# Four layers of a vision tower: scores between transposes and outputs, scaling on GpSimd, shared chunks ahead of the search, layer ends and the scan's block boundary

## The chip, the cores and the metric

The kernel runs on one core of one Trainium2 chip, in float32. The metric is the device time of one execution in microseconds (us). Engines are named as in the profile: PE is TensorE (matmuls and transposes; PEld are its weight loads), DVE is VectorE, ACT is ScalarE, POOL is GpSimd, SP is SyncE, which here only sends DMAs. Line numbers are those of the kernel before.

## The reference, cut to what matters

2048 tokens (32 images of 64 patches) of 192 features pass a tokenizer and four layers, each an attention part and a feed-forward part, both with a layer norm in front and a residual behind:

```python
h = tok(x)
h = h + attn0(ln(h)); h = h + moe0(ln(h))   # softmax attention, 12 heads of 16; 8 experts, top 2, gelu
h = h + attn1(ln(h)); h = h + moe1(ln(h))   # rotary, causal, 12 heads of 64; 16 experts that choose 256 tokens each, and a shared one
h = h + attn2(ln(h)); h = h + ffn2(ln(h))   # Nystrom attention, 64 landmarks, 6 iterations of an inverse
h = h + mamba3(ln(h)); h = h + moe3(ln(h))  # two directions, 16 states; 8 experts, top 1
```

Attention sequences are the 64 patches of an image. In the second layer's experts `topk(sigmoid(x @ gate).T, 256)` picks the tokens, `y[ids] += out * score` collects them, and `silu(x Ws_g) * (x Ws_u) @ Ws_d` is added for every token. In the third attention `out = (kernel_1 @ inv(kernel_2)) @ (kernel_3 @ v)`. The scan is, for each of 384 channels and 16 states,

```python
h = dA_t * h + dBu_t;  y = sum_n(h[n] * C_t[n]) + u * D;  y = y * silu(z)
```

## The kernel before, in words

The residual `R.h` lies in SBUF as 16 tiles of 128 tokens by 192 features. The program (L2850 on) runs one phase after the other. A phase (L53) is a block in which each engine has a program of its own; at its end every engine drains and meets the others (L58, L61). Within a phase the order on each engine is that in which the instructions are written, and semaphores (`s.name`, counted up with `then_inc`, waited for with `wait_ge`) order engines against one another. `normalise` (L259) starts each part with `stats(g)` on VectorE over four groups of four tiles of `R.h`.

*Attention.* `attend` (L540) works through 16 tiles of 128 tokens, two images by twelve heads. Per tile TensorE computes `scores(t)` (L612); VectorE makes the softmax's arguments (`probs`: L687 and L688 in the first layer; L693, L695, L697, L698 in the second, with the mask); ScalarE takes the exponential (L746); VectorE sums and inverts (`norm`: L705, L708); `scaled` (L592) multiplies by the inverse; TensorE transposes the result (`turn`, L625), ScalarE copies the transposes to `pt` (L756), and TensorE multiplies by V (`apply`, L643), whose results ScalarE copies out (L767, L773; `s.oT`). With `keep` given (the third layer) `square` (L650, L659) takes the place of `apply`: two groups of matmuls, and `sums` (L715, L718) and `outs` (L723) on VectorE behind them. In the two layers without `keep` scaling is GpSimd's, in the third VectorE's; there GpSimd copies V into `pt` per tile. TensorE's order is three tiles of scores, then for each t `scores(t+3)`, `turn(t)`, `apply(t)` or `square(t)`. After the third attention's tiles the phase `nw` computes the inverse.

*Experts.* Each layer with experts has a router, a `dispatch` (L1507; `choose`, L1692, in the second layer), `expert_blocks` (L1331) and `add_rows` (L1662). Dispatch writes the normalised tokens to `xd` and zeros to `yd`, both in HBM. `expert_blocks` gathers rows of `xd` by indirect DMA, and adds each block's results to rows of `yd` by indirect DMAs on GpSimd's queue. `add_rows`, a phase by itself, loads `yd` and adds it to `R.h`. At the very end a phase `out` stores `R.h`.

*Choose.* A threshold for each of 16 experts is found bit by bit in 30 steps: VectorE compares and counts, TensorE sums the counts over partitions (`pn`, L1824), VectorE decides (L1886). In each step TensorE also does a half chunk of the shared expert (`shared_up`, L1803: 12 chunks, 24 halves), or from step 24 two tiles of `shared_down`; four tiles of it stand behind the transposes that follow the search. The weights are the last that SyncE sends for at the start, and the scores come in the right layout through a store and a load (`sg`).

*Scan.* `mamba_scan` (L2200 on) works through 8 blocks (two directions by four blocks of 512 tokens) of 16 states by 3 groups of 128 channels. For state n and group c: TensorE spreads B over the partitions (`rows`, L2328: `ms_w`), VectorE multiplies by dt*u (L2484) and scans (L2490), ScalarE makes dA (L2427), GpSimd multiplies by C (L2290), and TensorE adds the product into the PSUM bank `py[c]` through an identity (L2362). The 16 states are the steps n of a block. In the free parts of the steps the next block's input is prepared through one PSUM bank, `early`: `product_in` (6), `convolve` (3), `product_x`, `product_dt` (3), each emptied by ScalarE before the next. At `ACT_SILU` = 9 ScalarE does two silus (L2387, L2388). The first block's preparation stands before the loop. At each block's start three D matmuls (L2344) open the banks `py`, once VectorE has read the last block's results (L2498, `s.out`).

## Time and profile before

| | |
|---|---|
| median of 3 runs | 3379.44 us (3373.45 to 3382.59) |
| profiled execution | 3387.39 us, span 3385.5 us, granted clock 0.851 |
| PE busy | 2708.0 us, 80% of the span |
| DVE busy | 1770.4 us, 52% |
| ACT busy | 1054.8 us, 31% |
| POOL busy | 1199.0 us, 35% |
| DMA | 179.37 MB, mean 53 GB/s |

The shares are means over some forty phases with different limits. The stages in the span: first attention's tiles 189 to 276 us, its experts 350 to 643; second attention's tiles 793 to 920, choose 970 to 1166, experts 1167 to 1443; third attention's tiles 1518 to 1662, inverse 1664 to 1957; scan 2196 to 3070; last experts 3158 to 3378. The clock column is the granted TensorE clock, 1.00 being 2.4 GHz and 0.50 being 1.2 GHz.

### The profile page before, as it was taken

Reading aid. Unit: us, or ns where it says so; the run is one execution under the profiler, and the core shown is the slowest. Engines: PE = TensorE matmul, PEld = TensorE weight load, DVE = VectorE, ACT = ScalarE, POOL = GpSimd, SP = SyncE. Lnnn points to the kernel's source line nnn. Section 1 sums busy time; section 2 is a strip of 40 time slices with the busy share of each in tenths; the row PEclk is TensorE's granted clock in tenths of the full one; section 3 lists DMA queues with packets and bytes.
Section 4 is the critical chain, followed back from the end, with each engine's and each line's share of the span. In section 5 each row is a group of like instructions: output and inputs, shape, how many; then the busy total and the mean of one; then the engine's idle time right before and its main releaser. Section 6 shows DMA issues by size and latency. Waiting matters only on the chain. (4 is left out here: it accounts for less than half of the span.)

```text
span 3385.5 us, 63652 instructions
## 1 busy us (share of the span) xinstructions
PE 2708.0 (80%) x24406; PEld 1886.5 (56%) x24406; DVE 1770.4 (52%) x3358; ACT 1054.8 (31%) x1765; POOL 1199.0 (35%) x986
## 2 busy tenths in 40 slices
PE   5776699597689699777799979678888778866596
PEld 5465699445655599644699958323333223313595
DVE  6353200275523722127677721329889889896222
ACT  2332144202411021122233322135454555543121
POOL 3011255260202033200266610006656556663153
PEclk9866799797775599886799988869999999998698
DMA  5000466300010155400000030001111111110364
GB/s 138 12 2 6 120 165 166 83 0 3 10 56 0 49 128 149 101 10 2 2 5 4 5 94 1 17 18 46 41 42 42 38 40 47 41 44 12 97 163 117
DMA packets 91338, 179.37 MB, mean 53 GB/s; under 512 B 15366, under 2 KB 55323, under 8 KB 87675
## 3 DMA queue, kind: packets, MB, share of 16 engines
q1 hardware_dynamic: 69610, 154.18, 16.6%
q0 software_dynamic: 21504, 22.03, 3.5%
q8 instruction: 162, 2.65, 0.3%
q14 instruction: 62, 0.50, 0.0%
HBM read 152.83 MB, written 23.35 MB: 52 GB/s over the span
## 5 line engine op out<-in xcount | busy, mean ns | idle before, releaser
L2290 POOL TENSOR_TENSOR ms_H<-ms_H,ms_Cs 128x512 f32<-128x512 f32 x384 | 487.9, 1299 | 379.9 <-DVE ms_H L2490 379.9
L2362 PE MATMUL ms_y<-ms_H,ident 128*128 128x512 f32 x768 | 407.2, 644 | 101.7 <-POOL ms_H L2290 91.8
L2427 ACT ACTIVATE ms_dA<-ms_dt,ms_A 128x504 f32<-128x504 f32 x384 | 266.1, 710 | 220.2 <-DVE ms_H L2490 216.6
L2362 PEld LDWEIGHTS ms_y<-ms_H,ident 128*128 128x128 f32 x768 | 135.7, 196 | 353.7 <-POOL ms_H L2290 281.4
L2490 DVE TENSOR_TENSOR_SCAN ms_H<-ms_dA,ms_x 128x512 f32<-128x512 f32 x256 | 297.3, 1203 | 16.0 <-ACT ms_dA L2427 15.8
L1189 POOL TENSOR_TENSOR nw_T<-nw_N,nw_i 128x384 f32<-128x384 f32 x192 | 188.8, 1016 | 99.9 <-DVE nw_N L1303 93.4
L2484 DVE TENSOR_TENSOR ms_x<-ms_w,ms_du 128x512 f32<-128x512 f32 x256 | 163.8, 686 | 49.7 <-PE ms_w L2328 47.9
L1436 PE MATMUL f1e_u<-f1e_xT,f1e_wu 96*128 96x256 f32 x768 | 170.8, 383 | 0.9 <-ACT f1e_xT L1462 0.9
L1436 PEld LDWEIGHTS f1e_u<-f1e_xT,f1e_wu 96*128 96x128 f32 x768 | 147.0, 192 | 21.0 <-issue 1.3
L2490 DVE TENSOR_TENSOR_SCAN ms_H<-ms_dA,ms_w 128x512 f32<-128x512 f32 x128 | 152.9, 1195 | 0.0
L1262 ACT ACTIVATE nw_Q<-nw_p 128x384 f32<-128x384 f32 x192 | 94.3, 491 | 187.3 <-PE nw_p L1208 187.3
L1208 PE MATMUL nw_p<-nw_T,nw_Q 64*64 64x64 f32 x4608 | 145.0, 218 | 6.8 <-DVE nw_T L1298 4.1
L1208 PE MATMUL nw_p<-nw_N 64*64 64x64 f32 x4608 | 144.7, 219 | 2.9 <-DVE nw_N L1292 2.9
L1208 PEld LDWEIGHTS nw_p<-nw_T,nw_Q 64*64 64x64 f32 x4608 | 139.5, 135 | 9.1 <-DVE nw_T L1298 5.1
L1208 PEld LDWEIGHTS nw_p<-nw_N 64*64 64x64 f32 x4608 | 140.7, 136 | 3.1 <-DVE nw_N L1292 3.1
L1503 DVE TENSOR_SCALAR f0e_ob<-f0e_d,f_score 128x192 f32<-128x192 f32 x48 | 17.8, 413 | 226.7 <-PE f0e_d L1446 226.7
L1436 PE MATMUL f0e_u<-f0e_xT,f0e_wu 96*128 96x256 f32 x576 | 131.8, 386 | 0.9 <-ACT f0e_xT L1462 0.9
L1298 DVE SCALAR_TENSOR_TENSOR nw_T<-nw_p,nw_T 128x384 f32<-128x384 f32 x192 | 105.1, 556 | 46.8 <-ACT nw_Q L1262 29.7
L1436 PEld LDWEIGHTS f0e_u<-f0e_xT,f0e_wu 96*128 96x128 f32 x576 | 111.1, 194 | 16.0 <-issue 1.3
L1436 PE MATMUL f3e_u<-f3e_xT,f3e_wu 96*128 96x256 f32 x512 | 115.8, 385 | 0.9 <-ACT f3e_xT L1462 0.9
L1303 DVE SCALAR_TENSOR_TENSOR nw_N<-nw_N,nw_p 128x384 f32<-128x384 f32 x192 | 102.4, 551 | 26.4 <-PE nw_p L1208 14.1
L1493 DVE TENSOR_TENSOR f1e_hT<-f1e_u,f1e_sg 128x256 f32<-128x256 f32 x96 | 40.8, 425 | 143.6 <-ACT f1e_sg L1473 143.6
(489 smaller groups left out, 5133.8 us busy)
## 6 DMA issues: line engine op xcount, KB each, us to landing
ms_Cs<-ms_C SPq DMA_DIRECT2D x128, 256.0 KB, 3.3
f1e_wu<-in_f_up SPq DMA_DIRECT2D x16, 1152.0 KB, 7.5
f0e_wu<-in_f_up SPq DMA_DIRECT2D x24, 576.0 KB, 4.0
f0e_wd<-in_f_down SPq DMA_DIRECT2D x24, 576.0 KB, 5.5
f3e_wu<-in_f_up SPq DMA_DIRECT2D x16, 768.0 KB, 5.6
f1e_wd<-in_f_down SPq DMA_DIRECT2D x16, 576.0 KB, 8.6
tok_xt<-in_x SPq DMA_DIRECT2D x16, 480.0 KB, 4.2
f3e_wd<-in_f_down SPq DMA_DIRECT2D x16, 384.0 KB, 6.0
```

The source lines that it names most:

```text
L1189: nc.gpsimd.tensor_tensor(T[c][:, HS * h:HS * h + HS], N[c][g % 2][:, HS * h:HS * h + HS], i15[:].unsqueeze(1).broadcast_to([P, HS, SEQ]), ...
L1208: last = nc.tensor.matmul(ps[c][at, h, o:o + SEQ], A[at, sl], B[at, sl], start=True, stop=True, skip_group_check=True)
L1262: nc.scalar.activation(part(Q[c], h), full(c, h), ACT.Copy, scale=1.0 / 28).then_inc(s.q, 1)
L1298: nc.vector.scalar_tensor_tensor(part(T[c], h), full(c, h), -1.0 / 49, part(T[c], h), ALU.mult, ALU.add).then_inc(s.y, 1)
L1303: nc.vector.scalar_tensor_tensor(part(N[c][g % 2], h), part(N[c][g % 2], h), 3.25, full(c, h), ALU.mult, ALU.add).then_inc(s.n, 1)
L1436: last = nc.tensor.matmul(up_ps[k][:, h * ROWS:(h + 1) * ROWS], wu[:, u, c, h * F + f * P:h * F + (f + 1) * P], xT[:, u, c], start=(c == 0 ...
L1493: nc.vector.tensor_tensor(hT[:, u, f], up_ps[k][:, ROWS:2 * ROWS], sg[:, k], ALU.mult).then_inc(s.hid, 1)
L2290: nc.gpsimd.tensor_tensor(H[:, q % RD], H[:, q % RD], Cs[:, n % RC], ALU.mult).then_inc(s.hc, 1)
L2362: nc.tensor.matmul(py[c][:], R.ident[:], H[:, (n * DC + c) % RD], start=False, stop=(n == NS - 1)).then_inc(s.yy, 1)
L2427: nc.scalar.activation(seqs(dA[:, q % RA])[:, :, 1:], seqs(dts[:, b, c])[:, :, 1:], ACT.Exp, scale=A[:, c, n:n + 1]).then_inc(s.ea, 1)
L2484: nc.vector.tensor_tensor(term(n, c), bc[n % 2][:], du[:, c], ALU.mult).then_inc(s.bu, 1)
L2490: nc.vector.tensor_tensor_scan(H[:, q % RD], dA[:, q % RA], term(n, c), 0.0, ALU.mult, ALU.add).then_inc(s.hh, 1)
```

## The change

- *attend*: four tiles of scores go up front, then the order is `turn(t)`, `scores(t+4)`, `apply(t)`, with `keep` `turn(t)`, `square(t)`, `scores(t+4)`. With `keep`, `scaled` goes from VectorE to GpSimd, ahead of the tile's copy of V; VectorE does `norm(t)` ahead of `sums(t-1)`.
- *Layer ends*: `yd` starts as a copy of `R.h` in place of zeros. When GpSimd has seen its last scatter land it counts `s.sum` up, and SyncE loads `yd` into `R.h` in four parts that the next normalise waits for one by one (`R.back`). In the last layer SyncE copies `yd` to the output, HBM to HBM. `add_rows` and the last `out` phase go. Dispatch's memset of zeros shrinks from 128x3072 to 128x384, that of choose goes; its copy of `R.h` waits for all 16 tiles of the shared expert.
- *choose*: four half chunks run before step 0, each step does the half chunk four further on, and all tiles of `shared_down` are done in the loop.
- *Scan*: the first block's preparation uses several PSUM banks in place of `early` alone. The D matmuls leave the block's start and are accumulated in steps 9, 11 and 15; the first y matmul of a block opens its bank and waits for `s.out`. The two silus are split: the second goes to step 12.

```diff
                 def stats(g):
+                    if R.due:
+                        dve.wait_ge(R.back[g], R.due)
...
                     sp.dma_start(tri[:], causal).then_inc(s.tri, 16)
+            def scaled(eng, t):
...
                     nc.gpsimd.memset(w[:].rearrange("p t n -> p (t n)"), 0.0).then_inc(s.z, 1)
                     for t in range(TILES):
+                        pool.wait_ge(s.rc, t + 1)
+                        scaled(nc.gpsimd, t).then_inc(s.pn, 1)
                         if t >= 1:
...
-                for t in range(3):
+                for t in range(4):
                     scores(t)
                 for t in range(TILES):
-                    if t + 3 < TILES:
-                        scores(t + 3)
                     turn(t)
                     if keep is None:
+                        if t + 4 < TILES:
+                            scores(t + 4)
                         apply(t)
                     else:
                         square(t)
+                        if t + 4 < TILES:
+                            scores(t + 4)
...
                         dve.wait_ge(s.pn, t - 1)
                     nc.vector.reciprocal(rc[:, t % 2], sm[:]).then_inc(s.rc, 1)
-                    if keep is not None:
-                        dve.wait_ge(s.rc, t + 1)
-                        scaled(nc.vector, t).then_inc(s.pn, 1)
...
                     if t + 2 < TILES:
                         probs(t + 2)
+                    norm(t)
                     if keep is not None and t >= 1:
                         sums(t - 1)
-                    norm(t)
-                    if keep is not None and t >= 1:
                         outs(t - 1)
                 if keep is not None:
...
                         sp.dma_start(bi[:, u], bias[bass.ds(e, 1)].rearrange("a p f -> (a p) f")).then_inc(sw[u], 16)
                     sp.dma_start(wd[:, u], down[bass.ds(e, 1)].rearrange("a p f d -> (a p) f d")).then_inc(sw[u], 16)
+                sp.wait_ge(s.sum, 1)
+                if out is None:
+                    for g in range(TILES // 4):
+                        sp.dma_start(R.h[:, 4 * g:4 * g + 4], dst[g * BLK:(g + 1) * BLK].rearrange("(t p) d -> p t d", p=P)).then_inc(R.back[g], 16)
+                    R.due += 16
+                else:
+                    sp.dma_start(out.rearrange("(p t) d -> p (t d)", p=P), dst[0:TOK].rearrange("(p t) d -> p (t d)", p=P)).then_inc(s.out, 16)
...
                                                      ob[:, j % 2, q], None, compute_op=ALU.add).then_inc(sst[j % 2], 16)
                 pool.wait_ge(sst[(NBLK - 1) % 2], 32 * ((NBLK - 1) // 2 + 1))
+                nc.gpsimd.sem_inc(s.sum, 1)
...
         put = m.sb("put", [P, N, 2, C])
-        zero = m.sb("zero", [P, TILES, D])
...
+                sp.dma_start(yd[0:TOK].rearrange("(t p) d -> p t d", p=P), R.h[:]).then_inc(s.x, 16)
                 sp.wait_ge(s.z, 1)
-                sp.dma_start(yd[0:TOK].rearrange("(t p) d -> p t d", p=P), zero[:]).then_inc(s.x, 16)
-                sp.dma_start(xd[TOK:TOK + ROWS].rearrange("(q p) d -> p q d", p=P), zero[:, 0:RT]).then_inc(s.x, 16)
-                sp.dma_start(yd[TOK:TOK + ROWS].rearrange("(q p) d -> p q d", p=P), zero[:, 0:RT]).then_inc(s.x, 16)
+                sp.dma_start(xd[TOK:TOK + ROWS].rearrange("(q p) d -> p q d", p=P), zero[:]).then_inc(s.x, 16)
+                sp.dma_start(yd[TOK:TOK + ROWS].rearrange("(q p) d -> p q d", p=P), zero[:]).then_inc(s.x, 16)
...
-                sp.dma_start(yd.rearrange("(t p) d -> p t d", p=P), zero[:]).then_inc(s.x, 16)
                 sp.dma_start(tok[:], I["f1_tok"]).then_inc(s.tk, 16)
                 sp.dma_start(io[:], I["f1_io"]).then_inc(s.tk, 16)
+                sp.wait_ge(s.acc, TILES)
+                sp.dma_start(yd.rearrange("(t p) d -> p t d", p=P), R.h[:]).then_inc(s.x, 16)
                 sp.wait_ge(s.x, 32)
             @block.gpsimd
             def _(pool):
                 nc.gpsimd.memset(one[:], 1.0)
                 nc.gpsimd.memset(thr[:], 0).then_inc(s.io, 1)
-                nc.gpsimd.memset(zero[:], 0.0).then_inc(s.z, 1)
...
                 pe.wait_ge(s.ws, 32)
+                AHEAD = 4
+                for k in range(AHEAD):
+                    shared_up(k // 2, k % 2)
                 for i in range(BITS):
                     pe.wait_ge(s.cnt, i + 1)
                     nc.tensor.matmul(pn[:, 0:1], same[:], cnt[:, 0:1], start=True, stop=True).then_inc(s.tot, 1)
-                    if i < 2 * CHUNKS:
-                        shared_up(i // 2, i % 2)
+                    k = i + AHEAD
+                    if k < 2 * CHUNKS:
+                        shared_up(k // 2, k % 2)
                     else:
-                        for t in range(2 * (i - 2 * CHUNKS), 2 * (i - 2 * CHUNKS) + 2):
+                        t = 2 * (k - 2 * CHUNKS)
+                        for t in range(t, min(t + 2, TILES)):
                             shared_down(t)
                 pe.wait_ge(s.n, 1)
...
                     last = nc.tensor.transpose(pt[:, (2 + h) * P:(3 + h) * P], sg[:, h * P:(h + 1) * P], R.ident[:])
                 last.then_inc(s.tt, 1)
-                for t in range(2 * (BITS - 2 * CHUNKS), TILES):
-                    shared_down(t)
...
 PE_X, PE_DT = 10, 12
+PE_D = (9, 11, 15)
...
+        first_in = [py[0], py[1], py[2], xx[0], xx[1], bc[1]]
+        first_conv = [early, py[0], py[1]]
...
-                def product_in(j, g):
-                    pe.wait_ge(s.free, j * USES + (g + 1))
+                def product_in(j, g, bank=early):
+                    if bank is early:
+                        pe.wait_ge(s.free, j * USES + (g + 1))
                     for c in range(KC):
-                        last = nc.tensor.matmul(early[:], win[:, c, g * P:(g + 1) * P], at(xp, j)[:, c],
...
                     last.then_inc(s.full, 1)
-                def convolve(j, c):
-                    pe.wait_ge(s.free, j * USES + (CONV + c + 1))
+                def convolve(j, c, bank=early, after=CONV):
+                    pe.wait_ge(s.free, j * USES + (after + c + 1))
...
                 for c in range(DC):
-                    product_dt(0, c)
+                    product_dt(0, c, first_dt[c])
                 pe.wait_ge(s.bcp, 1)
                 rows(0, 0, 0)
                 for i, b, last_block in each(pe):
...
@@ -2357,10 +2361,16 @@
                                 product_x(i + 1, 1 - b)
                             elif PE_DT <= n < PE_DT + DC:
                                 product_dt(i + 1, n - PE_DT)
+                        if n == 0:
+                            pe.wait_ge(s.out, i * DC + 1)
+                        if n in PE_D:
+                            c = PE_D.index(n)
+                            nc.tensor.matmul(py[c][:], diag[:, c, 4], us[:, b, c], start=False, stop=False)
                         for c in range(DC):
                             pe.wait_ge(s.hc, i * ST + (n * DC + c + 1) + RC * DC)
                             nc.tensor.matmul(py[c][:], R.ident[:], H[:, (n * DC + c) % RD],
-                                             start=False, stop=(n == NS - 1)).then_inc(s.yy, 1)
+                                             start=(n == 0), stop=(n == NS - 1)).then_inc(s.yy, 1)
...
-                def store_dt(j, b, c):
+                def store_dt(j, b, c, bank=early):
                     act.wait_ge(s.full, j * USES + (DTS + c + 1))
-                    nc.scalar.activation(dts[:, b, c], early[:], ACT.Identity, bias=db[:, c:c + 1]).then_inc(s.free, 1)
+                    nc.scalar.activation(dts[:, b, c], bank[:], ACT.Identity, bias=db[:, c:c + 1]).then_inc(s.free, 1)
                     act.wait_ge(s.free, j * USES + (DTS + c + 2))
...
                                 store_conv(i + 1, 1 - b, n - ACT_CONV)
                             if n == ACT_SILU:
-                                silus(i + 1, 1 - b)
+                                silu_u(i + 1, 1 - b)
+                            if n == ACT_Z:
+                                silu_z(i + 1)
```

## Rows read from the trace of the kernel before

**Rows 1.** Windows: stretch, length, busy time (records) per engine, clock, DMA share, GB/s.

```profile
190.00:276.00 86.00, 62.07 (x1584) 51.36 (x1584) 48.01 (x64) 41.25 (x64) 23.51 (x16) 0.55 0.01 2
790.00:895.00 105.00, 73.27 (x2205) 65.38 (x2201) 75.65 (x93) 47.77 (x77) 19.14 (x13) 0.79 0.02 4
840.00:850.00 10.00, 6.04 (x199) 5.29 (x190) 8.05 (x11) 5.93 (x10) 2.95 (x2) 1.00 0.02 4
980.00:985.00 5.00, 1.92 (x5) 0.29 (x3) 0.00 (x0) 2.46 (x3) 0.00 (x0) 0.99 0.21 26
985.00:990.00 5.00, 1.83 (x4) 1.27 (x5) 1.02 (x5) 0.00 (x0) 0.00 (x0) 0.50 0.78 244
1030.00:1035.00 5.00, 5.00 (x10) 2.42 (x10) 1.07 (x6) 0.37 (x1) 0.00 (x0) 0.50 0.00 0
1515.00:1665.00 150.00, 104.85 (x1745) 69.53 (x1743) 99.05 (x136) 31.60 (x49) 12.00 (x19) 0.67 0.01 2
2203.00:2230.00 27.00, 22.69 (x25) 7.08 (x25) 2.71 (x14) 3.59 (x6) 0.00 (x0) 0.50 0.00 0
2600.00:2700.00 100.00, 81.59 (x175) 31.25 (x175) 89.91 (x102) 53.33 (x74) 59.33 (x47) 0.93 0.15 43
```

**Rows 2.** Timeline, first attention: start, duration, engine, line; in brackets idle before.

```profile
215.07 0.98 ACT L773 ACTIVATE a_aT<-a0a_X 64x384 f32<-64x384 f32 x2 [1.62 <-PE a0a_X L643]
216.08 0.84 ACT L746 ACTIVATE xn<-xn 128x768 f32<-128x768 f32 x1
216.08 1.54 PE L625 MATMUL a0a_T<-ident,xn 128*128 128x128 f32 x6
217.66 0.81 ACT L756 ACTIVATE a0a_pt<-a0a_T 128x768 f32<-128x768 f32 x1 [0.74 <-PE a0a_T L625]
218.52 1.50 PE L643 MATMUL a0a_X<-a0a_pt,a_V 64*32 64x64 f32 x48 [0.90 <-ACT a0a_pt L756]
```

**Rows 3.** Second attention: L693 over all tiles, then the timeline of one tile.

```profile
L693 DVE SCALAR_TENSOR_TENSOR xn<-a1a_S,a1a_tri x16: 895/958/959, 796.7 to 891.5; 128x768 f32<-128x768 f32 x16
838.58 1.72 PE L612 MATMUL a1a_S<-a1k_K,a_Q 32*64 32x64 f32 x96
840.50 1.47 POOL L592 TENSOR_TENSOR xn<-xn,a1a_rc 128x768 f32<-128x768 f32 x1 [7.80 <-DVE a1a_rc L708]
842.02 0.87 PE L625 MATMUL a1a_T<-ident,xn 128*128 128x128 f32 x6 [1.72 <-POOL xn L592]
```

**Rows 4.** Third attention: costliest groups (idle before, its releaser), then L723 over all tiles.

```profile
L625 PE MATMUL a2a_T<-ident,xn 128*128 128x128 f32 x96 | 17.6, 332 | 19.2 <-DVE xn L592 19.2
L723 DVE TENSOR_TENSOR a_M<-a2a_X,a2a_rd x16: 949/950/958, 1539.2 to 1661.8; 128x768 f32<-128x768 f32 x16
```

**Rows 5.** Timeline of the search on VectorE, a slow and a fast step.

```profile
1077.19 0.22 DVE L1886 TENSOR_SCALAR f1r_bit<-f1r_pn,f1r_pwf 128x1 int32<-128x1 f32 x1 [2.25 <-PE f1r_pn L1824]
1093.92 0.22 DVE L1886 TENSOR_SCALAR f1r_bit<-f1r_pn,f1r_pwf 128x1 int32<-128x1 f32 x1 [0.58 <-PE f1r_pn L1824]
```

**Rows 6.** End of the first layer's experts: the drain, then the timeline.

```profile
L58 POOLq DRAIN  x3: 34/40/4877, 626.7 to 643.9; - x3
632.27 0.38 SPq L1669 DMA_DIRECT2D f0a_y<-f_y  x1
644.00 1.14 DVE L295 BATCH_NORM_STATS2 na_st<-h 128x6 f32<-128x192 f32 x4 [0.70 <-PEq L61]
```

**Rows 7.** A projection of the first layer, then the timeline between two blocks.

```profile
L430 PE MATMUL a0p_p<-xnT,a0p_w x96: 592/592/1219, 122.1 to 166.0; 96*128 96x512 f32 x96
2373.16 5.01 PE L2344 MATMUL ms_y<-ms_u,ms_diag 128*128 128x512 f32 x6 [7.75 <-DVE m_yg L2498]
2378.51 0.70 DVE L2484 TENSOR_TENSOR ms_x<-ms_w,ms_du 128x512 f32<-128x512 f32 x1 [5.41 <-PE ms_w L2328]
```

**Rows 8.** Timeline of the scan at the second silu.

```profile
2426.57 1.47 ACT L2388 ACTIVATE m_yg<-m_yg  x1
2430.20 1.22 DVE L2490 TENSOR_TENSOR_SCAN ms_H<-ms_dA,ms_x 128x512 f32<-128x512 f32 x1 [2.24 <-ACT ms_dA L2427]
```

More of the change, by code:

```diff
@@ L1368, in expert_blocks @@
         with phase(nc, tag, "w0", "w1", "x0", "x1", "tr", "xt", "up", "gate", "hid", "down", "ev",
-                   "st0", "st1", "stored", "ro") as (block, s):
+                   "st0", "st1", "stored", "ro", "sum", "out") as (block, s):
             sx, sw, sst = (s.x0, s.x1), (s.w0, s.w1), (s.st0, s.st1)
@@ L1659, in _ @@
                 nc.vector.tensor_copy(score[:], po[:, C:2 * C])
-def add_rows(nc, R, tag, yd):
-    with Mem(nc, tag) as m:
-        y = m.sb("y", [P, TILES, D])
-        with phase(nc, tag, "y") as (block, s):
-            @block.sync
-            def _(sp):
-                sp.dma_start(y[:], yd[0:TOK].rearrange("(t p) d -> p t d", p=P)).then_inc(s.y, 16)
-            @block.vector
-            def _(dve):
-                dve.wait_ge(s.y, 16)
-                nc.vector.tensor_tensor(R.h[:], R.h[:], y[:], ALU.add)
 def ffn1(nc, R, I):
@@ L2319, in product_x, with product_dt @@
                     last.then_inc(s.full, 1)
-                def product_dt(j, c):
-                    pe.wait_ge(s.free, j * USES + (DTS + c + 1))
-                    nc.tensor.matmul(early[:], dw[dtr, c * P:(c + 1) * P], rest[dtr, :], start=True, stop=True).then_inc(s.full, 1)
+                def product_dt(j, c, bank=early):
+                    if bank is early:
+                        pe.wait_ge(s.free, j * USES + (DTS + c + 1))
+                    nc.tensor.matmul(bank[:], dw[dtr, c * P:(c + 1) * P], rest[dtr, :], start=True, stop=True).then_inc(s.full, 1)
                 def rows(i, n, b):
@@ L2341, in _ @@
                 for i, b, last_block in each(pe):
-                    pe.wait_ge(s.out, i * DC + 1)
-                    for c in range(DC):
-                        nc.tensor.matmul(py[c][:], diag[:, c, 4], us[:, b, c], start=True, stop=False)
                     for n in range(NS):
@@ L2858, in program @@
         R.xnT = st.enter_context(nc.sbuf_tensor("xnT", [KP, KC, TOK], F32))
+        R.back = [nc.alloc_semaphore(f"back{g}") for g in range(TILES // 4)]
+        R.due = 0
+        R.out = out
         constants(nc, R)
@@ L2880, in _ @@
             def _(sp):
+                if R.due:
+                    for back in R.back:
+                        sp.wait_ge(back, R.due)
                 sp.dma_start(out.rearrange("(t p) d -> p t d", p=P), R.h[:]).then_inc(s.d, 16)
```

49 lines of the change are left out of this document (26 added, 23 removed).

## Prediction

> **What bounds the kernel now.** I read the page's sections 1 and 2 first. TensorE is busy for 80% of the span, VectorE for 52%, and the granted clock swings between five tenths and full, so the kernel is a string of stages, each with its own bound. I then took each stage that the diff touches by itself: busy time and granted clock of short stretches, the timeline over one period, and the first and last start of a line that occurs once per tile.
>
> The first attention's period is 5.02 us (ScalarE's copy of the transposed tile starts at 217.66, and the one before it at 212.64). TensorE does the scores, transposes for 1.54, idles 0.90 for that copy of 0.81, and does the outputs for 1.50, with the clock at 0.55 [rows 1, 2]. The second takes (891.5 - 796.7)/15 = 6.3 us a tile, and 6.40 over the last eleven intervals, from 821.11. Its 1.72 of scores stands in front of the transposes of a tile whose scaling GpSimd has just ended: TensorE comes free at 840.30, and goes on at 842.02, when the 1.47 on GpSimd is over; the clock is 0.79 over the stage, 1.00 here [rows 1, 3]. The third takes (1661.8 - 1539.2)/15 = 8.17 us a tile, with 19.2 us of idle TensorE before its transposes, all put down to VectorE's scaling, at clock 0.67 [rows 1, 4].
>
> The shared expert's search has 30 dependent steps. At 1030 it is bound by TensorE at 0.50 of the clock, the 1.2 GHz level, VectorE idle for 2.25 before each decision; at 1093.92 it idles 0.58 [rows 1, 5]. Between 985 and 990 the clock stands at 0.50, and at 0.99 just before [rows 1].
>
> At each layer end GpSimd drains for 4.9 to 5.3 us, then a load and an add run alone, and the next layer's statistics start at 644.00, 17.3 us after the drain began [rows 6]. In the scan VectorE is the bound: busy 89.91 of 100 us, TensorE 81.59 at clock 0.93 [rows 1]. Its largest gap in a block is 5.41 before L2484, because the row matmuls are queued behind six D matmuls of 5.01 that wait 7.75 for the output products on VectorE [rows 7].
>
> **The change part by part.** The sum is made against the profiled execution, 3387.4 us, which lies 8.0 above the median of 3379.4. All savings are differences inside the span, so I take them off the median.
>
> *First attention: 11.* Scores go where the idle 0.90 is, so TensorE's own work (scores 1.14, transposes and outputs about 1.44 each without their pipelined ends, 4.02 at half clock) no longer contains a wait. The ring that is left is ScalarE's: outputs' copies 0.98, exponential 0.84, transposed copy 0.81, about 0.17 in all between engines, then 1.44 to 1.50 of outputs [rows 2]: 4.25 at half clock, 3.7 at full. VectorE's tile is 0.96 + 0.96 + 0.94 + 0.23 = 3.1, a floor under that. I take 4.0, in the middle, since an idle stretch of each tile goes and the clock may rise; so 11 tiles by 1.0, and 2.4 for the first scores issued earlier less 2 for the outputs of one more tile at the end. Bounds: 4.25 each gives 8 less what starts late, so 4; 3.5 gives 16.
>
> *Second attention: 7.* The two-tile ring of scores 1.72, VectorE 4.0 and 1.2, scaling 1.47, transposes 0.87, copy 0.90 and outputs 1.67 loses the front tile's scores; it was 11.97 and becomes about 9.4 for two. But a wait that the scores covered comes up: transposes of t+1 now stand straight behind outputs of t and need ScalarE's copies of 0.98, of the size of the first loop's [rows 2], about 1.15 with the signal. The period is then 5.45 at full clock, and 7.9 at half. The stage's clock of 0.79 [rows 1] lies between, nearer to full after the first tiles; I take 5.9: 0.5 by 11, plus 3.7 from the start less 2 at the end. Bounds: 6.5 gives -4, 5.3 gives 13.
>
> *Third attention: 16.* TensorE's chain per tile is transposes 0.87 to 1.54, idle 0.90, L650 2.2 to 2.9, outputs 1.36 to 1.88, scores 0.83 to 1.22: 6.1 at full, 8.1 at half clock. VectorE loses 0.96 and sums to 5.3. GpSimd takes 1.47, with its tile copy behind it, as it does for the second loop [rows 3]. The 19.2/16 = 1.2 of idle goes [rows 4], which alone would be 7.0 a tile: 7.1 by 15 gives 16. Bounds: 5 if half clock holds, 30 at full clock throughout. VectorE's operations of 0.95 and 0.96 run at those times beside GpSimd's 1.47 at 840.50 [rows 3], so I charge nothing for the neighbour. The Trainium skill (SBUF — State Buffer, "Who interferes with whom") has VectorE's second port pair shared with GpSimd under an exclusive lock, so that a two-source VectorE operation and GpSimd's scaling block each other; by that rule up to 1.47 by 16, or 23, would be added and this part would lose 7; the rows do not show such a lengthening in the second attention.
>
> *Search: 38.* Four half chunks run before the first step. The sigmoids end near 982, the weights were sent for at about 972 and need 5.0, so these matmuls fill what is now idle, 982.6 to 989.4 (16 by 0.427). So the engine goes from logits at clock 0.99 straight to work, and does not stand idle ahead of the clock's fall [rows 1]. A step is then VectorE's chain, 2.17 against 3.84 (the spacing of the six fast last steps, and of the 24 before). 20 steps by 2.2, 8 by 2.5 with outputs, 2 by 2.1, end the last decision at about 1056 and not at 1096: 38 with the four last outputs, which stood behind the transposes. If the clock stays at half as now, the same matmuls are issued in the same time: 0, between -2 and 5.
>
> *Layer ends: 38.* The copy to h is issued as GpSimd's drain begins: the add (3.36), a phase's end and the load (from 632.27 to 639.95 is 7.7 us for 1.5 MB) lie behind that drain now. The statistics go from 644.00 to about 632.9: 11.1, and 11.0 at the second layer, whose drain is 5.27 [rows 6]. In the last one 3361.0 to 3385.1 becomes a copy of memory to memory; the load's 7.4 us is the nearest row (3366.99 to 3374.40), taken as 7.5 to 9: end at 3370, 15.2 (12 to 16). Zeros: GpSimd's memset of 2.66, beside which VectorE's cast took 2.52, shrinks to an eighth; 1.0 together (0 to 3). The copy h to yd takes the place of the zeros' copy in the queue, of equal size. Cover gone (the loads wait behind the drain) costs 15 over three places.
>
> *Scan: 66.* Prologue: product_in waits 0.69 after each 3.78 for a bank that ScalarE is emptying, at the half level [rows 1]. With six banks TensorE runs like the projection, 96 records in 43.9 us or 0.457 each [rows 7]. The 24 input and 24 convolution records take 11 each at that rate, and 2 more for a start at half clock: 24, against 42.3 now (2203.1 to 2245.4). That is 18, and 0.9 more in the step projection: 19 (1 to 22; 1 if only the waits of 0.69 and 0.78 count and half clock stays). Boundaries: L2484's 5.41 goes seven times, 5.41 to 5.8 each, but the D matmuls (0.86 each at full clock) then stand in steps 9, 11 and 15, in which TensorE has 5.12 of time and no other product: 37 (30 to 40) [rows 7]. Split silus: at 2426.57 the 1.47 of the second silu stands before the exponentials that VectorE waits 2.24 for; it moves to step 12, where ScalarE idles: 1.47 by 7 = 10 (4 to 20) [rows 8]. One more pair of table loads of 1.28 a block goes into ScalarE's idle of 5 us; uncovered that is -9.
>
> Sum: 11 + 7 + 16 + 38 + 38 + 66 = 176. From 3379.4 that is **3203 us**, and the profiled execution 3211.
>
> **The rivals.**
> (1) *The search stays at the half level.* For it: the clock fell there at 985 in an idle stretch of 7 us, and small gaps stay in every step. Against it: at 1.00 in the second attention TensorE was busy only 6.04 of 10 us [rows 1], and the last six steps ran fast. Time 3203 + 38 = 3241. The Trainium skill (TensorE: Matmul & The Clock Gate, "A second HAM failure mode: psum-queue depth-cycling") says that frequent small idles between groups make the clock swing between its levels; by that rule the search is no better than now and the time 3241; the row at 840 speaks against it, the one at 1030 for it.
> (2) *The attentions give nothing:* ScalarE's ring at 4.9 in the first, the new 1.15 wait at half clock in the second, VectorE late in the third. 3203 + 34 = 3237. For it, the small margins of each ring; against it, the idle times that the rows name.
> (3) *The other side: the scan becomes TensorE's.* A block of 101.8 us holds 101.8 by 0.816 by 0.93 = 77 us of TensorE work at full clock [rows 1]. At granted clock c a block takes 77/c. With the rest won, the change is lost from (176 - 57)/8 = 15 us over the present 101.8, c = 0.66. At c = 0.60 it is 128 a block: 3203 + 8 by (128 - 94.5) = 3471. For it: the new D matmuls go where TensorE rested between products. Against it: the present clock of 0.93, and a boundary pause of 7.75 that ends.
> (4) *The loads do not pass the drain:* 3203 + 15 = 3218, inside the range.
>
> **How the numbers follow.** The sum 0.74, (4) 0.04, (1) 0.10, (2) 0.09, (3) 0.03. The scan's bounds (35 to 82) and the search's are the widest; together with (1) and (2), 3165 to 3250. What this kernel's measurement can tell from no change is 0.3%, 10 us. Faster 0.96, within 0.3% 0.01, slower 0.03 by (3).
>
> **What would show it.** L693 spaced by 5.9, L723 by 7.1, L756 of the first attention by 4.0. Granted clock near 1.00 from 990 to 1050 and the last L1886 near 1030 in the changed span (the first attention and layer end come off). Statistics 6 to 7 us after GpSimd's last scatter. L2484's idle group near 10 in place of 47.9, and a scan block of 94 to 95. The forecast is wrong if the clock of the search is 0.5, or if blocks stay above 100.

## The result

The changed kernel takes 3167.81 us (median of 4 runs, 3164.95 to 3169.99), the kernel before 3381.02 us beside it; the ratio is 0.9365, with a 95% interval of 0.935 to 0.938. That is 213 us gained, where the forecast was 176 (3203 us, range 3165 to 3250): inside the range, 3 us from its end. The profiled execution has a span of 3167.8 us at a granted clock of 0.89, against 3385.5 us at 0.851.

From the page of the changed kernel, the busy times and the granted clock in 40 slices:

```profile
PE 2595.8 (82%) x24406; PEld 1828.7 (58%) x24406; DVE 1741.6 (55%) x3339; ACT 1072.0 (34%) x1779; POOL 1212.7 (38%) x1001
PEclk9888699898979599988999988879998889998699
```

TensorE did the same 24406 instructions in 112 us less of busy time: it was not given less to do, it was run at a higher clock. Which stages these are is seen in the windows of the changed kernel; columns as in [rows 1]:

```profile
189.00:260.00 71.00, 42.97 (x1632) 35.79 (x1632) 48.07 (x64) 43.24 (x65) 23.54 (x16) 0.88 0.01 3
766.00:879.00 113.00, 77.99 (x2400) 69.63 (x2400) 78.61 (x96) 58.69 (x97) 23.55 (x16) 0.82 0.02 4
945.00:1020.00 75.00, 69.62 (x252) 38.92 (x252) 33.00 (x153) 19.84 (x42) 24.62 (x28) 1.00 0.13 39
1430.00:1527.00 97.00, 71.23 (x1696) 49.59 (x1696) 79.70 (x112) 31.46 (x49) 33.40 (x33) 0.90 0.01 2
2063.00:2100.00 37.00, 25.82 (x54) 10.74 (x54) 3.03 (x15) 12.36 (x17) 3.18 (x2) 0.86 0.10 22
2300.00:2400.00 100.00, 85.70 (x183) 33.15 (x183) 96.67 (x107) 59.80 (x82) 64.08 (x50) 0.92 0.16 44
```

In this order they are the first attention (clock 0.88, was 0.55), the second (0.82; 0.76 over the same tiles before), the search (1.00, was 0.50), the third attention (0.90, was 0.66 over its tiles), the first block's preparation in the scan, and a stretch inside the scan, where VectorE is now busy 96.67 of 100 us (was 89.91) and TensorE's clock is as before. The clocks of before in brackets are those of the same stages; [rows 1] has 0.55 and 0.67 over nearly the same stretches of the first and third.

The lengths of the stages, first to last instruction of each in the two traces, in us, beside the terms of the forecast:

| stage | before | after | gained | forecast |
|---|---|---|---|---|
| first attention | 88.0 | 70.7 | 17.3 | 11 |
| second attention | 123.1 | 113.0 | 10.1 | 7 |
| choose, with the search | 196.1 | 154.6 | 41.5 | 38 |
| third attention | 144.0 | 97.3 | 46.7 | 16 |
| layer ends and zeros | | | 41 | 38 |
| scan | 874.1 | 807.8 | 66.3 | 66 |
| inverse, not touched | 295.2 | 297.3 | -2.1 | 0 |

The layer ends are the stretches that begin with the experts' last operation, GpSimd's issue of the last scatter. They went from 19.5 to 7.8 us up to the next statistics, from 32.5 to 21.3 for the second, with the norm that follows, and from 26.7 to 9.9 at the end; 1.4 came from the dispatches. The table adds up to the 218 us between the two spans but for 3 us of small differences.

**The attentions.** Timeline of the changed kernel in the first attention, then one row of the second:

```profile
240.35 0.81 ACT L759 ACTIVATE a0a_pt<-a0a_T 128x768 f32<-128x768 f32 x1
241.22 0.88 PE L647 MATMUL a0a_X<-a0a_pt,a_V 64*32 64x64 f32 x48 [1.24 <-ACT a0a_pt L759]
846.28 0.85 PE L629 MATMUL a1a_T<-ident,xn 128*128 128x128 f32 x6 [1.16 <-ACT a_Q L770]
```

The copy of the transposed tile now starts every 3.68 us (240.35, 244.03; 5.02 before, [rows 2]). TensorE's idle before the outputs has not gone, it is 1.24: it sits in ScalarE's ring. In the second, TensorE waits 1.16 before its transposes for ScalarE's copies (L770), the wait that the forecast expected to come up; L702 is 5.40 apart at full clock.

The third attention, VectorE's last line per tile over all tiles, and TensorE's transposes with the idle time before them, answering to [rows 4]:

```profile
L727 DVE TENSOR_TENSOR a_M<-a2a_X,a2a_rd x16: 957/958/959, 1450.1 to 1526.2; 128x768 f32<-128x768 f32 x16
L629 PE MATMUL a2a_T<-ident,xn 128*128 128x128 f32 x96 | 14.6, 291 | 3.9 <-POOL xn L584 3.6 <-DVE a2a_dn L719 0.2
```

(1526.2 - 1450.1)/15 = 5.07 us a tile, where it was 8.17. TensorE idles 3.9 us before its transposes in place of 19.2.

**The search** at 961.48, answering to [rows 5]: VectorE waits 0.58 in 28 of the 30 steps. The first 21 decisions are 2.17 us apart; of the last nine intervals four are 2.17, four 2.55 and one 3.23, in the steps with `shared_down` tiles.

```profile
961.48 0.22 DVE L1884 TENSOR_SCALAR f1r_bit<-f1r_pn,f1r_pwf 128x1 int32<-128x1 f32 x1 [0.58 <-PE f1r_pn L1822]
```

**Layer end and scan.** GpSimd's drain, the four loads and the first statistics, answering to [rows 6]; and VectorE's first product and first scan of a state in the scan, over the whole stage (busy, mean ns, then idle before):

```profile
L58 POOLq DRAIN  x2: 40/2457/4874, 609.9 to 615.5; - x2
609.83 2.04 SPq L1392 DMA_DIRECT2D h<-f_y  x4
615.56 2.18 DVE L297 BATCH_NORM_STATS2 na_st<-h 128x6 f32<-128x192 f32 x8 [11.95 <-PEq L61]
```

```profile
L2499 DVE TENSOR_TENSOR ms_x<-ms_w,ms_du 128x512 f32<-128x512 f32 x256 | 163.9, 686 | 14.1 <-PE ms_w L2334 12.2 <-DVE ms_du L2487 1.4
L2505 DVE TENSOR_TENSOR_SCAN ms_H<-ms_dA,ms_x 128x512 f32<-128x512 f32 x256 | 296.9, 1200 | 6.4 <-ACT ms_dA L2440 6.1
2311.95 5.05 PE L2372 MATMUL ms_y<-ms_H,ident 128*128 128x512 f32 x6 [5.88 <-DVE m_yg L2513]
```

The loads are issued at 609.83 as the drain begins at 609.9, and the statistics start at 615.56, 0.8 behind its end. In the scan VectorE's idle for `ms_w` is 12.2 us, and was 47.9. The last row is TensorE's first y matmuls of a block, which now carry the wait for the outputs that the D matmuls had [rows 7].

### The profile page after: what moved, and what is told of

Its sections match the earlier page's. It is cut to its first block and busy times, and to the rows that moved or that the text cites. A ratio compares the mean times of both kernels' runs of the same rounds, so it can differ in the third digit from the quotient of the medians.

```text
span 3167.8 us, 63588 instructions
## 1 busy us (share of the span) xinstructions
PE 2595.8 (82%) x24406; PEld 1828.7 (58%) x24406; DVE 1741.6 (55%) x3339; ACT 1072.0 (34%) x1779; POOL 1212.7 (38%) x1001
## 5 line engine op out<-in xcount | busy, mean ns | idle before, releaser
L2372 PE MATMUL ms_y<-ms_H,ident 128*128 128x512 f32 x768 | 420.9, 668 | 111.3 <-POOL ms_H L2295 68.3
L2372 PEld LDWEIGHTS ms_y<-ms_H,ident 128*128 128x128 f32 x768 | 143.5, 204 | 366.0 <-POOL ms_H L2295 263.0
L2499 DVE TENSOR_TENSOR ms_x<-ms_w,ms_du 128x512 f32<-128x512 f32 x256 | 163.9, 686 | 14.1 <-PE ms_w L2334 12.2
```

The lines of the kernel that those rows point to most:

```text
L2372: nc.tensor.matmul(py[c][:], R.ident[:], H[:, (n * DC + c) % RD], start=(n == 0), stop=(n == NS - 1)).then_inc(s.yy, 1)
L2499: nc.vector.tensor_tensor(term(n, c), bc[n % 2][:], du[:, c], ALU.mult).then_inc(s.bu, 1)
```

## The experiments

All are the changed kernel with one part undone or changed. Each was timed in three rounds (the last in five) beside the kernel before, 3378 to 3380 us in all of them. Stages that a run leaves alone vary by some us too (see the last section), so what an edit is worth is taken from the length of its stage.

**Nothing ahead of the search.**

```diff
-                AHEAD = 4
+                AHEAD = 0
...
+                for t in range(2 * (BITS + AHEAD - 2 * CHUNKS), TILES):
+                    shared_down(t)
```

> The changed kernel with no half chunk ahead of the search; each step does its own, and the last four tiles of the shared expert stand behind the transposes again. Theory A (the clock is kept by the work that starts at once): TensorE idles about 7 us before the first step, the granted clock falls to 0.50 and the steps take 3.84 as before the change; first to last decision 107 us in place of 65.6, whole time about 3168 + 38 = 3206. Rival B (the lead takes the chunks off the steps' chain, the clock is not the point): steps stay near 2.2 at full clock, the search ends at most 7 us later, whole time 3171 to 3176.

Measured: 3207.65 us, ratio 0.949 (0.9455 to 0.9525), choose 196.0 us. A window over the search, the first step and a later one:

```profile
930.00:1040.00 110.00, 102.71 (x168) 46.93 (x167) 26.08 (x127) 16.81 (x30) 15.18 (x12) 0.53 0.09 25
943.78 0.56 PE L1822 MATMUL f1r_pn<-f1r_cnt,f1r_same 128*128 128x1 f32 x2 [6.24 <-DVE f1r_junk L1882]
959.83 0.22 DVE L1886 TENSOR_SCALAR f1r_bit<-f1r_pn,f1r_pwf 128x1 int32<-128x1 f32 x1 [2.25 <-PE f1r_pn L1822]
```

The clock is 0.53, TensorE had stood idle 6.24 before the first step, and VectorE idles 2.25 again. Inside the steps TensorE hardly rests and the clock is at the half level all the same:

```profile
944.00:1042.00 98.00, 96.95 (x161) 47.31 (x162) 25.59 (x125) 13.59 (x26) 15.78 (x13) 0.50 0.04 12
```

Theory A.

**Matmuls that nobody reads in the place of the half chunks.**

```diff
-                AHEAD = 4
+                AHEAD = 0
+                pe.wait_ge(s.sg, NB)
+                for k in range(8):
+                    nc.tensor.matmul(pt[:], wsu[:, 0, 0:P], R.xnT[:, 0, 0:BLK], start=True, stop=True)
...
```

> As the kernel without half chunks ahead, but TensorE does eight matmuls of 512 columns into a bank that nothing reads, where the half chunks ahead were. Leaves the output as it is. Theory A (it is the clock): the steps run at 2.2 at full clock although no real work was moved, and the whole time is 3168 to 3178, the last tiles of the shared expert being the difference. Rival B (it is the moved work): the steps take 3.84 and the time is about 3206.

Measured: 3172.33 us, ratio 0.9381 (0.9349 to 0.9414), choose 154.7 us (154.6 in the changed kernel). Window over the search, and the added matmuls:

```profile
935.00:1015.00 80.00, 77.75 (x258) 38.99 (x256) 32.77 (x154) 20.03 (x40) 22.16 (x24) 1.00 0.09 26
939.99 7.10 PE L1820 MATMUL f1r_pt<-xnT,f1r_wsu 96*128 96x512 f32 x16 [0.77 <-ACT f1r_sc L1864]
```

Clock 1.00 to the end of the search. The idle before TensorE's first work after the logits is 0.77 in place of 6.24. No chunk was moved forward, and the whole of the 41.4 us (196.0 less 154.6) is there. Theory A. So the lead of four half chunks is worth nothing as moved work; what it does is to keep TensorE from standing idle there.

**The old order in the first two attentions** (three tiles up front, `scores(t+3)` ahead of `turn(t)`).

> The changed kernel with the old order of TensorE in the first two attentions. Theory A: first attention 88 us in place of 71 at clock 0.55, second 123 in place of 113: 27 us longer, whole time 3195. Rival B (the clock in these stages comes from what ran before them, not from the order): first attention's clock stays over 0.8 and its loss is 10 or less, whole time 3180 to 3185.

Measured: 3186.09 us, ratio 0.9438 (0.9418 to 0.9459). The first attention takes 87.1 us at clock 0.59:

```profile
187.00:275.00 88.00, 61.66 (x1632) 50.95 (x1632) 48.21 (x64) 43.29 (x65) 23.52 (x16) 0.59 0.01 2
```

The second takes 119.5. The order is the cause in both: 16.4 us in the first and 6 to 10 in the second, which took 109.8 to 113.5 in the kernels in which nothing of it was changed. Theory A, though the medians are 18 apart and not 27; choose, which this run leaves alone, took 151.4 in it and 154.4 to 154.7 in most others.

**The third attention, one edit at a time.** Four runs. First its scaling back on VectorE:

```diff
-                        pool.wait_ge(s.rc, t + 1)
-                        scaled(nc.gpsimd, t).then_inc(s.pn, 1)
...
+                    if keep is not None:
+                        dve.wait_ge(s.rc, t + 1)
+                        scaled(nc.vector, t).then_inc(s.pn, 1)
```

> The changed kernel with the third attention's scaling back on VectorE, the new order of TensorE kept. Theory A (after the reorder VectorE is the bound at 5.2 a tile, and the order brought the clock back): VectorE sums to 5.3 + 0.96, so 6.2 a tile, 16 us longer, whole time 3183, clock in the stage about 0.85. Rival B (taking the scaling off VectorE is what brought the clock back): the stage falls to the 8.2 a tile and clock 0.67 of before, 46 us longer, whole time 3214.

Measured: 3176.78 us, ratio 0.9393 (0.9361 to 0.9426); the stage takes 109.1 us, 12 longer, at clock 0.86. Theory A in its number, 4 us less than expected for the stage; its reason, that TensorE's order brought the clock back, falls with the next run.

Then TensorE's order as before the change, in this stage alone:

> The changed kernel with the third attention's TensorE order as before the change (three tiles of scores up front, then scores, transposes, square), the scaling on GpSimd kept. Theory A (the order brings most of it): period 7 to 8, clock below 0.75, 25 to 45 us longer, whole time 3193 to 3213. Rival B (GpSimd's scaling brings most): period under 6, whole time 3168 to 3180.

Measured: 3167.82 us, ratio 0.9369 (0.9336 to 0.9402); the stage takes 97.2 us, as without the edit. TensorE's order does nothing here. The number is Rival B's, but its reason, that the scaling brings most, does not agree with the run before: the scaling is worth 12 of 46.7. One edit was left, VectorE's norm of a tile ahead of the sums of the one before:

```diff
+                    if keep is not None and t >= 1:
+                        sums(t - 1)
                     norm(t)
                     if keep is not None and t >= 1:
-                        sums(t - 1)
                         outs(t - 1)
```

> The changed kernel with VectorE's order in the third attention as before the change: the sums of tile t-1 ahead of the norm of tile t; TensorE's new order and GpSimd's scaling stay. Theory A (the gain of the stage comes from the norm's new place, which takes the square of t-1 and its sums off the ring that ends in the transposes of t): the ring is transposes 0.87, copy 0.90, half sums 1.56, sums 1.19, norm 1.2, scaling 1.47 = 7.2 at full clock and 9 at half; the stage takes 115 to 140 us in place of 97, the clock falls under 0.8, whole time 3185 to 3210. Rival B (any one of the three edits is enough): the stage stays under 100, whole time within 5 us of 3168.

Measured: 3224.26 us, ratio 0.9543 (0.9513 to 0.9572); the stage takes 158.5 us at clock 0.65. That is 61 longer than with the norm's new place, beyond Theory A's 18 to 43, and 14 longer than before the change. Theory A's mechanism, with a size beyond its range. The timeline of this kernel shows the ring:

```profile
1482.59 0.96 DVE L719 TENSOR_REDUCE a2a_dn<-a2a_T 128x12 f32<-128x768 f32 x1 [3.99 <-PE a2a_T L654]
1483.85 0.95 DVE L712 TENSOR_REDUCE a2a_sm<-xn 128x12 f32<-128x768 f32 x1
1485.14 1.47 POOL L584 TENSOR_TENSOR xn<-xn,a2a_rc 128x768 f32<-128x768 f32 x1 [7.37 <-DVE a2a_rc L715]
1486.67 0.87 PE L629 MATMUL a2a_T<-ident,xn 128*128 128x128 f32 x6 [1.34 <-POOL xn L584]
1488.44 2.93 PE L654 MATMUL a2a_T<-xn,a2q_half 128*128 128x384 f32 x4 [0.90 <-ACT a2a_pt L760]
```

TensorE's half sums end near 1482.55; then VectorE does the sums of that tile (0.96 and 0.23), then only the norm of the next (0.95 and 0.23), then GpSimd scales (1.47), and TensorE, which has idled, transposes (0.87), waits for the copy (0.90) and does the half sums (2.93, at the half level). 2.5 + 1.5 + 0.9 + 0.9 + 2.9 = 8.8, and the next L719 starts 8.82 after the first (over the stage `outs` are 8.8 or 9.5 apart, 9.15 in the mean). With the scaling of 0.96 on VectorE in place of 1.47 the same ring would be 8.3, near the 8.17 of before; that is an estimate.

Last, both other edits undone and the norm's place kept:

> The changed kernel with both other edits of the third attention undone (old order of TensorE, scaling on VectorE), the norm ahead of the sums kept. Theory A: VectorE bounds the stage at 6.0 to 6.2 a tile, 109 us as with the scaling alone undone, whole time 3177 to 3180. Rival B (one of the two others was needed): 8 a tile, 140 us, 3210.

Measured: 3174.6 us, ratio 0.9396 (0.9366 to 0.9427); the stage takes 109.1 us at 0.86, to the tenth what it took with the scaling alone undone. Theory A. The sum of the stage is settled: the norm's place 34.9 (144.0 to 109.1), GpSimd's scaling 11.8 on top of that, and TensorE's order 0. With the norm in its old place the two other edits together make the stage 14 longer than before (144.0 to 158.5). No run separates the two there; the 0.5 that the scaling adds to the ring makes some 8 of the 14, by estimate.

**The D matmuls at the start of a block.**

```diff
+                    pe.wait_ge(s.out, i * DC + 1)
+                    for c in range(DC):
+                        nc.tensor.matmul(py[c][:], diag[:, c, 4], us[:, b, c], start=True, stop=False)
...
-                        if n in PE_D:
-                            c = PE_D.index(n)
-                            nc.tensor.matmul(py[c][:], diag[:, c, 4], us[:, b, c], start=False, stop=False)
...
```

> The changed kernel with the D matmuls back at the start of a block (the first block's step projection through one bank, 1 us). Theory A (the D matmuls behind the output wait made the gap): VectorE idles 5.4 before the first products of each of seven blocks, 37 longer less the 2.6 a block that the D matmuls take in the steps if these are bound by TensorE there; whole time 3198 to 3206. Rival B (ScalarE's and TensorE's other new order made the gain): under 10 longer, 3168 to 3178.

Measured: 3195.24 us, ratio 0.9456 (0.9441 to 0.9472); the scan takes 841.3 us, 33.5 longer. VectorE's first product over the stage:

```profile
L2496 DVE TENSOR_TENSOR ms_x<-ms_w,ms_du 128x512 f32<-128x512 f32 x256 | 163.7, 685 | 47.4 <-PE ms_w L2334 45.6 <-DVE ms_du L2484 1.4
```

45.6 us of idle for `ms_w` against 12.2: the difference, 33.4, is the whole loss of the stage. The medians are 27.4 apart, 3 us under Theory A's low end; the inverse, which this run leaves alone, was 3.2 shorter in it. Theory A.

**The second silu at step 9 again** (`ACT_Z = 9`).

> The changed kernel with the second silu of a block straight behind the first, at step 9. Theory A (the second silu stands before exponentials that VectorE waits for): 1.5 a block, 10 us longer, 3178, and VectorE's idle before the scans for dA rises from 6 to about 16. Rival B (the table loads that the split adds cost as much as it gains): within 3 us of 3168.

Measured: 3174.61 us, ratio 0.9391 (0.9375 to 0.9406); the scan takes 815.1 us, 7.3 longer. VectorE's first scan of a state over the stage:

```profile
L2505 DVE TENSOR_TENSOR_SCAN ms_H<-ms_dA,ms_x 128x512 f32<-128x512 f32 x256 | 297.0, 1200 | 16.0 <-ACT ms_dA L2440 15.7
```

15.7 us of idle for `ms_dA`, and 6.1 in the changed kernel: 9.6, of which 1.4 comes back where VectorE waits for `ms_w`, 10.8 and not 12.2. The changed kernel has fourteen more table loads in the scan than this one (47 and not 33; 22 and not 15 of them at the exponential's line), 1.28 us each, and they are hidden. Theory A, 2.7 us less than it said.

**The scan's first block through one PSUM bank.**

> The changed kernel with the scan's first block prepared through one PSUM bank. Theory A (idle times between groups hold the clock at half): the preparation takes 42 us in place of 24 at clock near 0.6, whole time 3186. Rival B (only the idles themselves are saved): 12 by 0.7 = 8 us longer, 3176, the clock at full.

Measured: 3184.92 us, ratio 0.9428 (0.9412 to 0.9443); the scan takes 831.2 us, 23.4 longer. The window of the preparation:

```profile
2055.00:2100.00 45.00, 32.17 (x40) 10.70 (x40) 3.03 (x15) 6.53 (x11) 3.19 (x2) 0.58 0.08 18
```

Clock 0.58, against 0.86 over the changed kernel's preparation. Theory A, and 23.4 where it said 18; the medians are 17 apart, with the second attention and the inverse each 3 us shorter in this run.

**The copies of yd in a phase of their own, behind the drain.**

> The changed kernel with its copies of yd (to R.h at two layer ends, to the output at the third) moved from the experts' phase into a phase of their own behind it; still no add, and yd still starts as R.h. Theory A (the drain of 4.9 to 5.3 hides the copies, and the rest of the gain is the add and its phase): the statistics start 4 to 5 later at each of two ends, the end comes 5.9 later, whole time 14 longer, 3182; the other 25 of the 39 gained at the layer ends stay. Rival B (the drain is as long as it is because transfers are under way, so it shrinks when they are gone): less than 5 longer, 3168 to 3173, and a drain of well under 4.9.

Measured: 3176.36 us, ratio 0.9392 (0.9375 to 0.9409). In this kernel's trace the loads and the statistics are at

```profile
614.12 2.04 SPq L1521 DMA_DIRECT2D h<-f_y  x4
617.61 2.31 DVE L297 BATCH_NORM_STATS2 na_st<-h 128x6 f32<-128x192 f32 x8 [15.44 <-DMA h<-f_y]
```

The stretches between the stages are 3.4, 3.8 and 6.1 longer than in the changed kernel, 13.3 together; the medians are 8.6 apart, within what they vary. The drain was 4.87 and 5.28, as in the changed kernel, though no loads were under way beside it. Theory A: issuing the loads ahead of the drain, without a phase of their own, is a third of the gain at the layer ends (13.3 of 41). The other two thirds stay in this run. Of them the add is 3.36 at each of the first two ends; the rest, with the load in four parts and the one copy at the last end, was not separated.

**A version aimed at what is left in the first two attentions.**

```diff
...
-                            scores(t + 4)
+                            scores(t + 4, (0,) if split else (0, 1))
                         apply(t)
+                        if split and t + 4 < TILES:
+                            scores(t + 4, (1,))
...
-                    if t + 2 < TILES:
+                    if keep is not None and t + 2 < TILES:
                         exps(t + 2)
                     act.wait_ge(s.t, t + 1)
...
+                    if keep is None and t + 2 < TILES:
+                        exps(t + 2)
                     act.wait_ge(s.pv, t + 1)
```

> The changed kernel and two edits that aim at what its trace shows in the first two attentions. ScalarE copies the transposed tile ahead of the exponential of two tiles later; in the second attention the scores of one image of the tile stand ahead of the outputs, those of the other behind them, over the wait of 1.16 for ScalarE's copies. Theory A (ScalarE's ring of 3.68 bounds the first, TensorE's of 5.4 with that wait the second): first attention 3.68 to VectorE's floor of 3.3 a tile, 71 to 66 us; second 5.4 to 5.0, 113 to 105; whole time 3168 - 12 = 3156. Rival B (the late exponential delays the norm, a new ring): no gain in the first or a loss of up to 5, whole time 3160 to 3173.

Measured: 3152.79 us, ratio 0.9334 (0.9309 to 0.936), the fastest kernel of the study, 15 us under the changed one. The first attention takes 63.9 us, 2 under Theory A's 66, where a tile takes 3.18 on average (3.62 in the changed kernel, its first tiles with it). The second takes 112.5, no gain: its period is 5.59 and was 5.40. The timeline shows what took the place of the wait:

```profile
815.02 0.96 DVE L704 SCALAR_TENSOR_TENSOR xn<-a1a_S,a1a_tri 128x768 f32<-128x768 f32 x1 [0.54 <-PE a1a_S L616]
816.09 0.87 PE L630 MATMUL a1a_T<-ident,xn 128*128 128x128 f32 x6 [1.12 <-POOL xn L584]
```

TensorE waits 1.12 for GpSimd's scaling. The second half of the scores ends 0.1 before L704 starts, VectorE idles 0.54 for it, and its operations of the tile and the scaling lie between that and the transposes. The first attention has the copy's new place alone, and gains by it. The second has both edits and no gain, so what it would do with either alone is open. So is part of the 15 us: of the 20.6 between the two profiled spans the first attention makes 6.8 and the second 0.5, and the rest lies in stages that this run leaves alone (choose, for one, took 151.4 us and not 154.6).

## Why the prediction was right, and where it missed

The time lay at the low end of the range, 35 us under the forecast and 3 us above the range's end. One step, the third attention, failed and makes 31 by itself; that the time is still inside owes to the width that the range had for other reasons. By its own steps:

*First attention: 11 forecast, 17.3 measured.* The ring was named rightly: 0.98 + 0.84 + 0.81 and the outputs, 3.7 at full clock, and the period came out 3.68. The value taken, 4.0, was a mean of the two levels; the stage was at 0.88, and at 1.00 from 207 us on. The bound of 16 was passed by 1.3.

*Second attention: 7 forecast, 10.1 measured,* inside -4 to 13. The new wait of 1.15 is there (1.16), and the period at full clock is 5.40 for 5.45. The terms missed both ways: the last eleven tiles came 5.53 apart and not 5.9, which gives 9.6 for 5.5; the start gave 5.3 for 3.7, and the end cost 4.8 for 2.

*Third attention: 16 forecast, 46.7 measured, bounds 5 to 30.* This step failed. It put the wait down to VectorE's scaling and priced what is left as TensorE's chain of 6.1 to 8.1. The row behind it, 19.2 us of idle put down to L592 [rows 4], names only the last operation of VectorE before the transposes; the ones that had to precede it, sums of t-1 and then norm of t, made the ring. The diff moves the norm ahead of the sums, and the forecast gave this edit no line and no price. It was the one that mattered: 34.9 of 46.7. With the ring broken, VectorE's own 5.3, which the forecast had worked out and set aside, was about the bound (5.07 a tile), and the clock rose from 0.66 to 0.90.

*Search: 38 forecast, 41.5 measured,* and a step came out at 2.17. The clock was the cause, as forecast. The forecast took 2.17 to be the spacing of the six last steps of before; only one of those intervals is 2.17, the others are 2.55 to 5.45, and the sum had its own 2.5 for such steps. What the runs add is that the moved chunks count for nothing. Rival 1 was not met: the clock stayed at 1.00 over the search, TensorE busy 69.62 of 75 us. The stage that tries its mechanism harder is the first attention, where TensorE idles 1.24 in each 3.68. There, and in two stretches of the third attention before the change, the windows are, in this order:

```profile
207.00:260.00 53.00, 32.66 (x1332) 27.10 (x1328) 35.24 (x49) 37.03 (x58) 20.60 (x14) 1.00 0.01 3
1555.00:1565.00 10.00, 5.76 (x122) 4.01 (x115) 9.09 (x12) 2.81 (x5) 0.35 (x1) 1.00 0.01 2
1613.00:1626.00 13.00, 10.77 (x126) 6.66 (x130) 7.99 (x11) 2.55 (x4) 0.35 (x1) 0.50 0.01 1
```

The first attention kept the full clock through all its short idle times once it had it, and the third one before the change went back and forth between the two levels (1.00 again from 1627 to 1630). The Trainium skill (TensorE: Matmul & The Clock Gate, "A second HAM failure mode: psum-queue depth-cycling") has the clock swing where TensorE idles for moments between groups of matmuls; the third attention's rows of before (1.00, then 0.50) agree with it, those of the changed first attention (1.00 for 53 us) do not. Why one loop keeps the level and another swings is not shown.

*Layer ends: 38 forecast, 41 measured.* The first two came out at 11.7 and 11.2 for 11.1 and 11.0, the last at 16.8 for 15.2, and the zeros at 1.4 for 1.0. That the loads are covered by the drain was priced at 15 and is 13.3.

*Scan: 66 forecast, 66.3 measured,* which is partly luck, as errors cancel: the boundary 33.5 for 37, the silu 7.3 for 10, the preparation 23.4 for 19 (its bound was 22). The further table loads are two a block, 18 us in all and not the 9 that the forecast charged if they were uncovered; they were covered. The boundary's idle of 5.4 did not go altogether: of 47.9 the changed kernel keeps 12.2 waits for `ms_w`, part of it seen at 2317.34 (0.39): the rows of the next state stand behind the six y matmuls that waited 5.88 for VectorE and then ran 5.05. Rival 3 did not come: TensorE's clock in the scan's windows is 0.92, before 0.93, and the blocks are 95 us long.

The sum's errors are +6, +3, +31, +3, +3, 0 and -2 for the inverse, which the change does not touch. But for the third attention the forecast would have been 11 us off by the two spans, and 6 by the medians.

*A price that was looked up in the wrong rows.* For the two-source rule of the Trainium skill I had read that VectorE's 0.95 at 840 to 842 was not lengthened beside GpSimd's scaling. These operations read PSUM for one of their sources. In the run with the scaling back on VectorE, whose two sources are both in SBUF, the timeline shows the case:

```profile
1481.06 0.96 DVE L584 TENSOR_TENSOR xn<-xn,a2a_rc 128x768 f32<-128x768 f32 x1
1481.33 0.90 POOL L593 COPY a2a_pt<-a2q_V 128x192 f32<-128x192 f32 x1 [5.20 <-PE a2a_X L661]
```

GpSimd's copy of V, 0.34 to 0.35 where no such scaling runs beside it, takes 0.90 and ends 0.2 behind VectorE's scaling, which began first. The Trainium skill (SBUF — State Buffer, "Who interferes with whom") has just this, an exclusive lock between the two; here it is GpSimd that waits and VectorE that keeps its 0.96. The loss of 7 worked out by it did not come: beside GpSimd's scaling in the changed kernel VectorE's two-source operations of this stage read PSUM for one source, and they kept their 0.96, as the scaling kept its 1.47.

## What to carry to other kernels

An idle time in the trace names the last operation before it, not the ring: follow that operation back on its own engine until the chain closes, and price every edit that changes an order in that ring, also the one that only swaps two lines on an engine that isn't busy. Where TensorE sits at the half level, look at what it did just before the level fell; keeping it at work over one idle stretch was worth 41 us here, more than any other single edit. Moving the scaling to a slower engine gained 12 us once VectorE was the bound. With the scaling still in a ring with TensorE it would add its further 0.5 us to every tile (and with TensorE's new order the stage was 14 us longer than before), so the order on VectorE has to be changed first.

## What the runs showed of the hardware

- TensorE at 0.99 to 1.00 before an idle stretch of 6.2 us came out of it at the half level and stayed there for 24 steps, busy 96.95 of 98 us; with 7.1 us of matmuls in that stretch it stayed at 1.00, busy 77.75 of 80 us. In the first attention it held 1.00 for 53 us in which it was busy 32.66.
- GpSimd's drain at the end of the experts' phases took 4.87 to 5.29 us, whether the loads of `yd` were under way beside it or not, and loads on SyncE's queue landed beside it.
- A GpSimd copy of 0.34 us took 0.90 where VectorE had just begun an operation with both sources in SBUF, and VectorE's 0.96 was not longer; beside VectorE operations with one source in PSUM neither was.
- Stages that were not changed differed between kernels: the second attention took 109.8 us at a clock of 0.86 and up to 113.5 at 0.82. The third's inverse took 293.6 to 301.3 at 0.99 in both, so that the clock does not explain that spread.
